# A two-layer graph network: feature order in the third pass, load and store order in the second, merged DMAs in the prologue

**Profiler page.** The page is one execution under the profiler, slowest core; times in us unless marked ns, Lnnn a source line. Parts: engine busy times, 40 slices in busy tenths (PEclk is TensorE's granted clock), DMA queues, the critical chain, the costliest instruction groups (busy, mean ns, idle before and its releaser), DMA issues.

```text
span 2203.9 us, 52353 instructions
## 1 busy us (share of the span) xinstructions
PE 1692.9 (77%) x12130; PEld 1589.0 (72%) x12130; DVE 1717.1 (78%) x6498; ACT 1374.2 (62%) x4121; POOL 1511.6 (69%) x1636
## 2 busy tenths in 40 slices
PE   6898898988989889898896655555547777777775
PEld 2698898988989888888886555455536666666665
DVE  2689999999998989989896777777746666666665
ACT  2588788877878778787786555545534444444443
POOL 3388878888888888877885354554557777777775
PEclk9999999999999999999998666665669999999999
DMA  5467777767776777767776555665644444444442
GB/s 190 134 245 244 250 256 244 243 243 248 256 248 242 239 250 258 249 238 242 247 253 235 164 193 191 202 203 190 200 131 118 124 134 140 137 128 134 139 141 82
DMA packets 191073, 441.04 MB, mean 200 GB/s; under 512 B 45342, under 2 KB 75356, under 8 KB 190878
## 3 DMA queue, kind: packets, MB, share of 16 engines
q1 hardware_dynamic: 143806, 366.02, 47.9%
q0 software_dynamic: 47232, 74.64, 12.6%
HBM read 215.26 MB, written 233.02 MB: 203 GB/s over the span
## 4 chain that ended last, share of the span: by engine, by line
PE 44%; DVE 24%; issue 11%; ACT 9%; DMA 6%; SPq 2%; POOL 2%; DVEq 1%; ACTq 0%; POOLq 0%
DVE st L1239 6%; PE bank L1015 5%; PE bank L1010 4%; PE bank L1191 4%; PE bank L1199 3%; ACT h L794 3%; PE bank L1016 3%; PE bank L1119 3%; PE bank L1212 3%; DVE st_e L1239 3%; PE bank L1200 2%; PE bank L1213 2%; DMA cv<-sum_tab 2%; DMA hb<-sum_tab 2%; PE bank L1093 2%
## 5 line engine op out<-in xcount | busy, mean ns | idle before, releaser
L686 POOL TENSOR_TENSOR yo<-x,h 128x320 f32<-128x320 f32 x392 | 363.2, 946 | 123.4 <-ACT h L794 116.0
L1015 PE MATMUL bank<-wp,hT 128*128 128x160 f32 x1568 | 374.2, 320 | 0.0
L637 POOL DMA_INDIRECT h_all<-h,i_put x196 | 197.6, 1008 | 216.2 <-issue 187.0
L794 ACT ACTIVATE h<-x,nmr,inv 128x160 f32<-128x160 f32 x784 | 342.2, 515 | 0.6 <-DVE nmr L1243 0.6
L637 POOL DMA_INDIRECT out<-yo,i_put x196 | 205.3, 1048 | 109.2 <-issue 88.3
L1015 PE MATMUL bank<-wp,eT 128*128 128x160 f32 x784 | 241.3, 397 | 49.4 <-ACT eR L927 43.7
L979 ACT ACTIVATE tot<-bank 128x160 f32<-128x160 f32 x196 | 59.7, 304 | 327.5 <-PE bank L1213 325.9
L1016 PE MATMUL bank<-wp,hR 128*128 128x64 f32 x1568 | 259.4, 247 | 0.0
L1016 PEld LDWEIGHTS bank<-wp,hR 128*128 128x128 f32 x1568 | 255.5, 190 | 0.0
L1387 DVE SCALAR_TENSOR_TENSOR x<-bank,scl,x_all 128x160 f32<-128x160 f32 x784 | 253.7, 365 | 1.0 <-PE bank L1016 0.6
L630 POOL DMA_INDIRECT h<-h_all,i_src x196 | 195.8, 999 | 68.4 <-issue 60.4
(11 more groups left out here) (164 smaller groups left out, 5385.8 us busy)
## 6 DMA issues: line engine op xcount, KB each, us to landing
x_all<-in_xa SPq DMA_DIRECT2D x98, 644.0 KB, 5.7
h_all<-h SPq DMA_DIRECT2D x98, 640.0 KB, 3.8
out<-yo SPq DMA_DIRECT2D x98, 640.0 KB, 4.1
q_row<-row_tab SPq DMA_DIRECT2D x98, 256.0 KB, 4.1
sum_tab<-tot SPq DMA_DIRECT2D x49, 322.0 KB, 3.7
own_tab<-x_d SPq DMA_DIRECT2D x49, 322.0 KB
x_all<-own_tab SPq DMA_DIRECT2D x49, 322.0 KB, 3.1
x_tab<-x SPq DMA_DIRECT2D x49, 320.0 KB
```

Source lines behind the costliest of these rows:

```text
L637: nc.gpsimd.indirect_dma_start(rows, bass.IndirectOffsetOnAxis(ap=index[:, t:t + 1], axis=0), tiles_of[:, t * D:(t + 1) * D], None, bounds ...
L686: ins = nc.gpsimd.tensor_tensor(yo[j][:, a:b], x1[j][:, a:b], h1[j][:, a:b], ALU.add)
L794: ins = nc.scalar.activation(h1[j][:, k * D:(k + 1) * D], x1[j][:, k * D:(k + 1) * D], ACT.Relu, bias=nmr2[j][:, k:k + 1], scale=inv2[j][: ...
L1015: nc.tensor.matmul(dst_ps, main[:, t * P:(t + 1) * P], wp[:, w:w + D], start=True, stop=False)
```

**Old kernel.**

| what | value |
| --- | --- |
| time, median of 3 runs | 2208.88 us (2205.89 to 2211.06) |
| time of the profiled execution | 2205.67 us |
| its span | 2203.9 us |
| granted TensorE clock, mean | 0.927 |
| PE busy | 1692.9 us (77%) |
| DVE (VectorE) busy | 1717.1 us (78%) |
| ACT (ScalarE) busy | 1374.2 us (62%) |
| POOL (GpSimd) busy | 1511.6 us (69%) |

**Task.**

```python
# x: (100000, 160); src, dst: (25000,), dst sorted; edge_attr_4 (E, 4), edge_attr_8 (E, 8), node_vec1 (N, 1)
h = relu(layernorm(x))
# layer 0: f = linear(h); weight = silu(edge_scalars @ fc_w1) @ fc_w2
# edge_feat from f[src], edge_attr and weight; mid = segment_sum(edge_feat, dst) / 4
# angle = 0.1 * mid_s @ lin3_w * attr
x = x + cos(angle) * self_linear(h) + sin(angle) * lin2(mid)
h = relu(layernorm(x))
# layer 1
ss, vv = h[:, :64][src], h[:, 64:].reshape(n, 32, 3)[src]
dot = einsum('eui,ei->eu', vv, e1)
out0 = C0 * (ss * e0 @ W1 + dot * INV3 @ W2)
p3 = (ss @ W3)[:, :, None] * e1[:, None, :] * INV3
p4 = einsum('eui,uw->ewi', vv * e0[:, :, None], W4) * INV3
p5 = einsum('eui,uw->ewi', cross(vv, e1[:, None, :]), W5) * INV6
m_agg = segment_sum(concat([out0, C1 * (p3 + p4 + p5)]), dst)
x = x + relu(linear(m_agg))
```

**Patch.** Prologue: t_last goes away. The host appends to dst_rows one column with the last destination of the row before, so t_row comes in two DMAs in place of four, and nothing waits for a fill of t_last. The DRAM copies of scalars_t, row_tab and edges are issued ahead of t_src, t_row and the first node blocks.

Second pass: a step issues first the load of sums, then that of own rows, then the store of x1 of the step four back and last that of h1 of the step six back (before: both stores of the step five back, then own rows, then sums). The first loads are issued between the last stores of the first pass. VectorE waits for the last block sums of the first pass (d_y) one step later.

Third pass: VectorE forms dot and cross of tile n before the message of tile n-2, not behind it; the gather waits for one semaphore in place of two.

```diff
             sp.dma_start(t_dst[:, :], dst).then_inc(s_tab_in, 16)
+            sp.dma_start(scalars_t.rearrange("q f p -> (q f) p"), scalars_t_in.rearrange("q f p -> (q f) p")).then_inc(s_rows, 16)
             sp.wait_ge(s_fill, 1)
             sp.dma_start(t_next[0:P - 1, :], dst[1:P, :]).then_inc(s_tab_in, 16)
             sp.dma_start(t_next[P - 1:P, 0:T - 1], dst[0:1, 1:T]).then_inc(s_tab_in, 16)
+            sp.dma_start(wp[:, :], wpack).then_inc(s_w, 16)
+            sp.dma_start(row_tab, dst_rows[:, 0:P]).then_inc(s_rows, 16)
+            sp.dma_start(edges.rearrange("p t f -> p (t f)"), edges_in.rearrange("p t f -> p (t f)")).then_inc(s_rows, 16)
             sp.dma_start(t_src[:, 0:T], src).then_inc(s_src_in, 16)
-            sp.dma_start(wp[:, :], wpack).then_inc(s_w, 16)
-
-            sp.wait_ge(s_fill, 2)
...
-            load_rows(dst_rows, s_row_in)
+            sp.dma_start(t_row[0][0:TA, :], dst_rows[0:TA, :]).then_inc(s_row_in, 16)
+            if T > P:
+                sp.dma_start(t_row[1][0:T - P, :], dst_rows[P:T, :]).then_inc(s_row_in, 16)
             for u in range(2):
                 sp.dma_start(x_in[u], x_u[u]).then_inc(d_in[u], 16)
-            sp.dma_start(edges.rearrange("p t f -> p (t f)"), edges_in.rearrange("p t f -> p (t f)")).then_inc(s_rows, 16)
-            sp.dma_start(scalars_t.rearrange("q f p -> (q f) p"), scalars_t_in.rearrange("q f p -> (q f) p")).then_inc(s_rows, 16)
-            sp.dma_start(row_tab, dst_rows).then_inc(s_rows, 16)
...
+            def p2_store_x1(q):
+                j = q.mod(2)
+                sp.wait_ge(r_x1, q.times(2, 2))
+                sp.dma_start(x1_tab[q.times(1)], x1[j][:, 0:GQ * D]).then_inc(r_stx[j], 16)
+
+            def p2_store_h1(q):
+                j = q.mod(2)
+                sp.wait_ge(r_h1, q.times(1, 1))
+                sp.dma_start(h1_tab[q.times(1)], h1[j][:, 0:GQ * D]).then_inc(r_sth[j], 16)
...
             def p2_step(v):
-                if (v - 5).within(Q):
-                    p2_store(v - 5)
-                if v.within(Q):
-                    p2_own(v)
                 if (v - 1).within(Q):
                     p2_sums(v - 1)
+                if v.within(Q):
+                    p2_own(v)
+                if (v - 4).within(Q):
+                    p2_store_x1(v - 4)
+                if (v - 6).within(Q):
+                    p2_store_h1(v - 6)
...
-            for v in range(U - 2, U + 3):
+            for v in range(U - 2, U + 2):
                 step(At(0, v), last=v == U - 1)
+            sp.wait_ge(d_x1, 4 * (U - 1))
+            for j in range(2):
+                sp.wait_ge(o_st[j], 16)
+                sp.wait_ge(e_st[j], 16)
+            p2_own(At(0, 0))
+            p2_sums(At(0, 0))
+            p2_own(At(0, 1))
+            p2_sums(At(0, 1))
+            step(At(0, U + 2))
             step(At(0, U + 3), laststore=True)
...
-            for v in range(8):
+            p2_own(At(0, 2))
+            p2_sums(At(0, 2))
+            p2_own(At(0, 3))
+            for v in range(4, 8):
                 p2_step(At(0, v))
...
-                wait(pool, m_ft, n.times(1, -7))
-                wait(pool, m_ss, n.times(1, -7))
+                wait(pool, m_ftr, n.times(1, -7))
                 gather(h1_all, h1[j], D, i_src[j], m_g[n.mod(8)], (t,))
...
-            v.wait_ge(d_y, 2 * U)
             for q in range(8):
+                if q == 1:
+                    v.wait_ge(d_y, 2 * U)
...
             def p3_slot(n):
                 if n.within(T):
                     p3_features(n)
+                    p3_dot_cross(n)
                 if (n - 2).within(T):
                     p3_message(n - 2)
-                if n.within(T):
-                    p3_dot_cross(n)
```

More of the change, by code:

```diff
@@ L146, in gnn_kernel @@
         t_next = sb("t_next", [P, T], i32)
-        t_last = two("t_last", [P, 1], i32)
-        t_row = two("t_row", [P, P], i32)
+        t_row = two("t_row", [P, P + 1], i32)
         c_row = two("c_row", [P, P])
@@ L383, in _, with load_rows @@
             sp.dma_start(t_next[P - 1:P, 0:T - 1], dst[0:1, 1:T]).then_inc(s_tab_in, 16)
+            sp.dma_start(wp[:, :], wpack).then_inc(s_w, 16)
+            sp.dma_start(row_tab, dst_rows[:, 0:P]).then_inc(s_rows, 16)
+            sp.dma_start(edges.rearrange("p t f -> p (t f)"), edges_in.rearrange("p t f -> p (t f)")).then_inc(s_rows, 16)
             sp.dma_start(t_src[:, 0:T], src).then_inc(s_src_in, 16)
-            sp.dma_start(wp[:, :], wpack).then_inc(s_w, 16)
-            sp.wait_ge(s_fill, 2)
[L389 to L395, removed]
-            load_rows(dst_rows, s_row_in)
+            sp.dma_start(t_row[0][0:TA, :], dst_rows[0:TA, :]).then_inc(s_row_in, 16)
+            if T > P:
+                sp.dma_start(t_row[1][0:T - P, :], dst_rows[P:T, :]).then_inc(s_row_in, 16)
             for u in range(2):
                 sp.dma_start(x_in[u], x_u[u]).then_inc(d_in[u], 16)
-            sp.dma_start(edges.rearrange("p t f -> p (t f)"), edges_in.rearrange("p t f -> p (t f)")).then_inc(s_rows, 16)
-            sp.dma_start(scalars_t.rearrange("q f p -> (q f) p"), scalars_t_in.rearrange("q f p -> (q f) p")).then_inc(s_rows, 16)
-            sp.dma_start(row_tab, dst_rows).then_inc(s_rows, 16)
+            def load_rows(rows, signal):
+                sp.dma_start(t_row[0][0:TA, 0:P], rows[0:TA, :]).then_inc(signal, 16)
+                sp.dma_start(t_row[0][1:TA, P:P + 1], rows[0:TA - 1, P - 1:P], allow_slow_non_contiguous=True).then_inc(signal, 16)
+                if T > P:
+                    sp.dma_start(t_row[1][0:T - P, 0:P], rows[P:T, :]).then_inc(signal, 16)
+                    sp.dma_start(t_row[1][0:T - P, P:P + 1], rows[P - 1:T - 1, P - 1:P], allow_slow_non_contiguous=True).then_inc(signal, 16)
             sp.wait_ge(s_flag, 1)
@@ L407, in _ @@
                 sp.wait_ge(s_src_in, 16)
-                sp.wait_ge(s_row_in, n_row)
+                sp.wait_ge(s_row_in, n_row // 2)
                 with sp.Fori(0, Q) as a:
@@ L541, in p2_sums @@
                 sp.dma_start(cv[q.mod(4)], sum_tab[q.times(1)]).then_inc(r_cv[q.mod(4)], 16)
-            def p2_store(q):
+            def p2_store_x1(q):
                 j = q.mod(2)
@@ L551, in p2_step @@
             def p2_step(v):
-                if (v - 5).within(Q):
-                    p2_store(v - 5)
+                if (v - 1).within(Q):
+                    p2_sums(v - 1)
                 if v.within(Q):
                     p2_own(v)
-                if (v - 1).within(Q):
-                    p2_sums(v - 1)
-            for v in range(8):
+                if (v - 4).within(Q):
[3 more added lines that the diff above has]
+            for v in range(U - 2, U + 2):
+                step(At(0, v), last=v == U - 1)
+            sp.wait_ge(d_x1, 4 * (U - 1))
[7 more added lines that the diff above has]
+            step(At(0, U + 2))
+            step(At(0, U + 3), laststore=True)
+            for j in range(2):
+                sp.wait_ge(e_st[j], 16 * ((Q + 1 - j) // 2))
+                sp.wait_ge(o_st[j], 16 * ((Q + 1 - j) // 2))
+            sp.wait_ge(d_x1, 4 * U)
+            p2_own(At(0, 2))
+            p2_sums(At(0, 2))
+            p2_own(At(0, 3))
+            for v in range(4, 8):
                 p2_step(At(0, v))
@@ L563, in _ @@
                     p2_step(At(i, c))
-            for v in range(Q - 1, Q + 5):
+            for v in range(Q - 1, Q + 6):
                 p2_step(At(0, v))
@@ L615, in _ @@
             nc.gpsimd.memset(t_next[:, :], N + 5).then_inc(s_fill, 1)
-            nc.gpsimd.memset(t_last[0][:, :], -1)
-            nc.gpsimd.memset(t_last[1][:, :], -1).then_inc(s_fill, 1)
             nc.gpsimd.memset(eps[:, :], EPS)
@@ L1288, in _ @@
                 v.wait_ge(k_tab, 64 + n_row)
-            v.wait_ge(s_row_in, n_row)
+            v.wait_ge(s_row_in, n_row // 2)
             for h in range(2 if T > P else 1):
                 r = min(T - h * P, P)
-                ins = V.tensor_tensor(c_row[h][0:r, :], t_row[h][0:r, :], t_last[h][0:r, :].to_broadcast([r, P]), ALU.is_equal)
+                ins = V.tensor_tensor(c_row[h][0:r, :], t_row[h][0:r, 0:P], t_row[h][0:r, P:P + 1].to_broadcast([r, P]), ALU.is_equal)
             ins.then_inc(s_car, 1)
@@ L1862, in by_tile @@
         return np.ascontiguousarray(np.swapaxes(a.reshape((T, P) + a.shape[1:]), 0, 1))
+    dst_rows = by_tile(w["dst"].astype(np.int32), N).T
+    before = np.concatenate([np.full((1, 1), -1, np.int32), dst_rows[:-1, P - 1:]])
     y, rows = w["edge_attr_4"], by_tile(w["edge_attr_8"], 0)
@@ L1868 @@
         "dst": by_tile(w["dst"].astype(np.int32), N),
-        "dst_rows": np.ascontiguousarray(by_tile(w["dst"].astype(np.int32), N).T),
+        "dst_rows": np.ascontiguousarray(np.concatenate([dst_rows, before], 1)),
         "number": np.ascontiguousarray(np.arange(T * P, dtype=np.float32).reshape(T, P).T),
```

**Effect.** The kernel now needs 5.4% less time.

The kernel took 2089.23 us (median of 4, 2085.9 to 2092.17) against 2207.39 us before on the same chips, a ratio of 0.946 with a 95% interval of 0.944 to 0.949: 118 us faster. The profiled execution of the kernel after has a span of 2086.7 us.

A forecast was written before the change was run, and what follows sets the result against it. VectorE was to be nearly full in the second pass and POOL to limit the third; 65 + 45 + 8 + 3 = 121 us gained, 110 us kept, gave 2099 us, range 2072 to 2142 us.

The forecast's parts named there:

- sum of 121 us: Whole kernel: forecast gains of 65 us second pass, 45 third pass, 8 prologue and 3 first loads, added up.
- two main mechanisms: Second pass: loads issued sooner end VectorE's stand, 65 us; third pass: cross products first open the loop with TensorE, 45 us.
- Second pass, 65 us forecast: Second pass: sums loaded about one step earlier, a pair falls from 16 to about 13.3 us, 24 x 2.7 us.
- Third pass, 45 us forecast: Third pass: TensorE's 0.78 us stand ends, POOL then limits a tile of 2.87 us to 2.63 us, 196 x 0.24 us.
- POOL's time for a tile: Third pass: two indirect DMAs of 1.01 us each with 0.30 us before each, 2.63 us a tile.
- Prologue, 8 us forecast: Prologue: the edge network's matmuls stand 10.79 us for scalars_t; earlier copies were counted as 8 us gained.
- the copies are now issued some 10 us earlier: Prologue: the step claiming copies issued some 10 us earlier shorten the matmuls' 10.79 us stand for scalars_t, counted 8 us.
- First loads ahead of the last stores, 3 us forecast: Start of the second pass: its first loads, issued ahead of the last stores, were to gain 3 us.
- The feared rival: Second pass: late h1 stores hold ScalarE and so VectorE, each pair 4 us longer, 2249 us; chance of slower 0.03.
- The discount: Whole kernel: of the 121 us summed only 110 us kept, for what other engines take back.

**Why the prediction was right, and which terms were off.**

The forecast was 2099 us, from a sum of 121 us of which 110 were kept; 118 us came. Its two main mechanisms held. That the sum came so near to 118 us is in part luck, as its errors went both ways. The main cause of the outcome is the second pass: its 64.5 us are more than half of the gain, and with its old order of loads and stores alone put back the kernel took 2156.3 us, 67 us more than the 2089.2 us of the changed kernel.

**Second pass, 65 us forecast, 64.5 measured: right in mechanism, the match in part luck.** The reasoning was that VectorE stood 2.94 us in every pair of steps for a load whose buffer had long been free, because the issue stood in SyncE's program order behind a store that waited for the step then running. Issued about a step sooner the load lands in time, and VectorE's own work bounds the pair at about 13.3 us. The mean pair came out at 2 x 6.65 = 13.3 us with VectorE 95% busy and no wait for sums in 250 us of trace. With the old order back, 17 waits of 3.1 us returned in 290 us. The load went only half a step sooner: it is issued 7.3 us before it is read, where it was 4.1 us, and that was enough for a load that takes about 4 us. In the middle of the pass a pair fell by more than the 2.7 us forecast: 21 pairs took 340.7 us before (1242.58 to 1583.31 us) and 275.1 us after (1230.25 to 1505.35 us), 16.2 and 13.1 us each, so the whole stand of 3.1 us went. The start of the pass gave some back, as VectorE there stood 3.29 and 2.27 us for loads of the third and the fourth step. With the first loads issued late the pass took 315.5 us, 68.0 less than before, and with only the steady order put back 389.0 us, 70.0 more than in the changed kernel; 68 to 70 us is what the order alone brings.

That the wait sat on SyncE and not in the DMA system is what the Trainium skill states on its page "DMA: Bandwidth & Descriptors", section "Anatomy of one DMA — SWDGE (gpsimd) path": semaphore waits are taken by the issuing sequencer before dispatch, not by the DMA engines. By that rule a blocked store delays every load behind it, and the trace agrees: in the kernel before, ScalarE finished an h1 at 1512.86 us, SyncE issued its store at 1512.88 us and the load of sums at 1514.17 us, 1.3 us behind the store.

**Third pass, 45 us forecast, 38.6 measured: right in mechanism, one term mis-sized.** The forecast said that the cross products, placed behind the message, closed a loop with TensorE (0.78 us of standing a tile), and that once it opened POOL's two indirect DMAs would set the pace. Both held. With the old order alone back the kernel took 2132.2 us and the tile 2.88 us. With half of the scatters left out the tile fell from 2.68 to 2.19 us, and in 280 us of the changed kernel POOL never stood longer than the 0.30 us before each of its DMAs; together they show that POOL is the limit. The term that was off is POOL's time for a tile. I took 2 x 1.01 + 2 x 0.30 = 2.63 us from one stretch of the trace before. Over the whole pass before, the gathers took 0.999 us and the scatters 1.048 us in the mean, 2.65 us with the gaps. After the change they took 1.045 and 1.059 us, 2.70 us with the gaps, and the tile took 2.68. The medians of both hardly moved (0.98 and 1.02 us); the few long ones, up to 1.6 us, make the difference. Why an indirect DMA is now and then half as long again, no run here tested. The sum also has a slip: 196 x 0.24 us is 47 us, not 45, so the term was 8 us too large by its own working. The Trainium skill, same page, section "Latency and other measured facts", puts the first byte of a DMA from GpSimd at about 1 us and gives descriptor emission on that engine as the reason. In the trace most of these DMAs hold POOL 0.98 us, which is near that figure; when the first byte moved, no run here measured.

**Prologue, 8 us forecast, 3.3 us at the edge network's first matmul and 2.4 us at the end of the first pass: mis-sized.** The step that failed was "the copies are now issued some 10 us earlier". The loads of scalars_t wait for all three copies, so the last of them counts. The chain of waits, before and then after:

```profile
4.74 6.84 SPq L394
...
14.19 8.13 DMA row_tab<-in_dst_rows
22.32 0.02 issue
22.33 2.03 DMA yo<-scalars_t
```

```profile
2.43 3.38 SPq L383
...
7.20 8.96 DMA edges<-in_edges_in
16.15 0.02 issue
16.17 4.93 DMA yo<-scalars_t
```

The last copy was issued 7.0 us sooner and took 0.8 us longer, so the loads were issued 6.2 us sooner; then they took 4.93 us instead of 2.03 us. Before, SyncE was held 6.84 us while it issued one of the four loads of t_row and t_last (line 394); the copies no longer stand behind it. But the one-row load of t_next (line 383), now behind the copy of scalars_t, holds SyncE 3.38 us where it held it 1.45 us. Why the loads of scalars_t took longer is argued from the timeline and not tested: the node blocks' loads, which share the DMA engines, are issued at 9.44 us, 6.7 us ahead of them, where it was 10.4 us.

**First loads ahead of the last stores, 3 us forecast, 11.2 us at the boundary: under-sized.** I counted the latency of a load only. What the early loads give is that two steps of the second pass run while the first pass still stores its last blocks. With those loads put back behind the stores, and all else kept, the first self product came 10.8 us later. But 3.5 us of that returned within the pass, since the third and the fourth step wait for loads that are late in both kernels, and the kernel as a whole took 2094.5 us, 3.5 us more by the ratios and 5.3 us by the medians. The whole-kernel intervals of the two kernels overlap, so that worth is known no closer than a few us. It is near the forecast of 3 us, while the marks show more at the boundary and less behind it.

**The feared rival did not come.** The forecast named the h1 store, now issued a step later, as the strongest way to lose: it might hold ScalarE and through it VectorE. ScalarE did stand for it, 4.6 us in 250 us of the second pass. Storing h1 a step sooner removed that wait and moved the kernel by 0.5 us, to 2089.7 us, because ScalarE then stood for VectorE instead.

**The discount.** The 11 us that I held back for what other engines might take were not needed: the terms that were too large (prologue and third pass, 12 us) and the one that was too small (boundary, 8 us) nearly cancel, which is luck.

**What to carry to other kernels.**

On a queue that issues in program order, ask of every load when its buffer came free and what stands ahead of it in the program; a store that waits for the current step delays loads that could have gone sooner. Put loads first and let the store wait, where the store's buffer has a step to spare. When an engine's order closes a loop with another engine, move the work that the other one needs ahead of the work that waits for it, and then price the next limit before counting the gain: here POOL, which looked 71% busy, could give only 0.2 us of the 0.78 us that TensorE stood, because a fixed 0.30 us goes before each of its DMAs.

**What the runs showed of the hardware that I had not expected.**

An engine with a busy share of 78% can be full: in the third pass of both kernels 0.30 us go before an indirect DMA of POOL even where nothing is waited for, so two DMAs of 1.05 us fill 2.7 us.

In the third pass the granted clock fell from 1.00 to 0.95 although TensorE became busier (203 to 220 us in 280 us); part of that rise is more tiles in the stretch (1541 matmuls where there were 1468), and part is longer matmuls, 0.143 us in the mean where it was 0.138, some of them at the lower of the clock's two levels, 1.2 GHz. In the kernel after, TensorE stood 2.05 us for features whose gather was late, and soon after its matmul pairs took longer:

```profile
1804.23 0.44 PE L1204 MATMUL bank<-ident,feat 128*128 128x128 f32 x2 [2.05 <-DVE feat L1756]
...
1804.61 0.44 PE L1225 MATMUL bank<-v_e,same 128*128 128x160 f32 x2
...
1807.04 0.74 PE L1225 MATMUL bank<-v_e,same 128*128 128x160 f32 x2
```

With half of the scatters left out, where those stands are gone (none is over 0.7 us in 250 us), the clock is 1.00 again with TensorE 91% busy. With the third pass's old order alone put back it is 1.00 too. So in these kernels the irregular standing goes with the lower clock, and the steady standing of 0.78 us a tile does not; that the one causes the other was not tested. Since POOL sets the pace of the pass in the kernel after, the clock is at most a small part of its time.
